# Tail windows of two half blocks in a conditional-sequence kernel: 38 windows become 34, the sort runs in two stages, and the first groups enter the last windows

## The chip, the cores and the metric

One core of one Trainium2 chip. The metric is the device time of one execution in microseconds, as the median of three runs; lower is better. Engines are named as in the profile: PE (TensorE), PEld (its weight loads), DVE (VectorE), ACT (ScalarE), POOL (GpSimd), SP (the queue that issues weight loads).

## What is computed

`x` is [128, 32, 128] in f32: 128 sequences of 32 tokens with 128 features. Each sequence has its own expert in stage 1 (of 8) and its own expert in stage 2 (of 16). Cut to what matters:

```python
x = rotate(x, theta[b], phi[b])                       # 4-element rotation, angles per sequence
h = gelu(x @ Wi[e1[b]] + bi[e1[b]])                   # 128 -> 512
r = h @ Wo[e1[b]] + bo[e1[b]] + x
x = layernorm(r) * gamma[e1[b]] + beta[e1[b]]         # end of stage 1
h = gelu(x @ down_W.T + down_b)                       # 128 -> 32
h = h @ expert_W[e2[b]].T + expert_b[e2[b]] + domain_emb[e2[b]]
x = layernorm(h @ up_W.T + up_b + x) * g2 + b2
U_o, V_o = gram_schmidt(U), gram_schmidt(V)           # 32 columns each, one after the other
basis = U_o @ V_o.T
out = x + strength(mean(x), safety[b]) * (x @ basis @ basis.T[:, :32] @ resp_w.T + resp_b + safety_bias)
```

## The kernel before

**Slots and windows.** The 128 sequences are sorted by their stage-1 expert on the chip. Each expert's run is padded to a multiple of Q = 4 slots, and four slots are one window of 4 x 32 = 128 tokens with one expert. `W = (B + E1 * (Q - 1)) // Q` = 38 windows hold every possible padding. Each window loads its expert's `wi` (256 KB) and `wo` (256 KB) from SP into four buffers each (`NWI = 4`).

**Prologue (0 to 16 us).** DVE makes one-hots, counts, positions; small matmuls turn them into `gi` (rows to gather), `tr` (rotation angles per slot), `ew_i`/`cw_i` (a window's expert and its place in the order of stage 2) and `vecW` (bias, gamma, beta per window). `by_order()` on PE (L936 to L940) makes what stage 2 needs by order; DVE unpacks it at L634 to L641. `gather(k)` on POOL (L264) fetches four windows of `x` by an indirect DMA.

**Main loop.** PE's window `w` is: `to_hidden(w)` (L881: 4 chunks of `wi`, each f32 matmul in two passes), `turn(w - 4)` (L903: transposes a normalized window), every fourth window `x_turn` (L869), `to_tokens(w - 1)` (L890 transposes `x` into the sum, L892 adds `bo`, L895 adds 4 chunks of `wo`). ACT's is `to_order(w - 4)` (L405: times gamma plus beta, into `x1T` at a place read from a register), four Gelus (L418), and at times `turn_a` (L364, L366) or `x_T` (L372). DVE's is `bn_stats` (L648), a shuffle (L652), `bn_aggr` (L655), `turn_b` (L618), `y1` (L667), and then one step of Gram-Schmidt (L671 to L679): windows 0 to 31 carry one of its 32 steps each. POOL's is that step's square root (L276, "gsv") and product (L279), then the window's `ve` and `rstd` (L285, L288), and at `w % 4 == 1` a gather. Within a step, L671 waits for L276, which waits for the shuffle L652, which waits for the last step's L679. Every engine runs its own list strictly in order. PE's `turn(w - 4)` waits for `y1` of that window, which is made in DVE's iteration `w - 1`.

After window 31 DVE makes `Zs`, `in_group` (L702), three-way bf16 splits (`split3`, L506 to L514) of the bias rows and of `rrow`; SP then stores and reloads them.

**Stage 2.** Eight groups of 16 sequences (`NQ = 8`): `down` (L992), `expert` (L1006, L1011), `residual` (L1023), `up` (L1032), statistics on DVE (L748), a power on POOL (L311), `normalize` on ACT (L463), `back` (L1042), gate, response (L1077) and the store (L324). `down`, `expert` and `up` use tiles of 32 columns, one for each of four 32-partition output strips. The five small matrix products `post(1)` to `post(5)` that end Gram-Schmidt lie between the first groups. The stage's first two steps, `t = -2, -1`, hold `down(0)`, `expert(0)`, `down(1)`.

Of the kernel before, what the change touches and what calls it, by code (L numbers as in the profile page):

```python
# [5 lines left out]
def cond_seq_program(nc, x, expert1_col, expert1_row, expert2_col, angles, l1_w,  # L6
# [5 lines left out]
    B, S, D = x.shape  # L12
# [6 lines left out]
    W = (B + E1 * (Q - 1)) // Q  # L19
    NSLOT = W * Q  # L20
    WP = -(-W // 4) * 4
    NP = 128
    NL = 4
    LAG = 5
    NY = 4
    NWI = 4
# [8 lines left out]
    NSB = NB * WB * Q  # L35
    KA = 2
# [8 lines left out]
    for name, n in (("before", B), ("expert", E1), ("before8", E3), ("part3", 1), ("part", 1), ("octet", 1), ("row", 1),  # L45
                    ("windows", WP), ("slots", NSB), ("ident", NP), ("below", A), ("eye32", A), ("third", 3),
                    ("in_group", H), ("win_at", WP), ("in_block", NB), ("in_last", NB), ("unfold", NP)):
        c_at[name] = (c_n, c_n + n)
        c_n += n

    ctx = ExitStack()
    with ctx:
# [15 lines left out]
        def param(name):  # L68
# [10 lines left out]
        xT = sb("xT", [D, NB * WB, NP])  # L79
# [4 lines left out]
        oh16 = sb("oh16", [NP, WP], bf16)  # L84
# [22 lines left out]
        vecW = sb("vecW", [D, IC + 2, W])  # L107
# [56 lines left out]
            tanh_done st_done o_done rrow_a rsp_a rsp_b rsp_c rsp_d rsp_done out_done  # L164
# [19 lines left out]
        UP = [bk[2], bk[4]]  # L184
        Z3 = [bk[5], bk[6]] * (NQ // 2 - 1) + [bk[5], UP[0]]
# [23 lines left out]
        def _(sp):  # L209
# [6 lines left out]
            for w in range(W):  # L216
                sp_load(w)
                e = sp_expert(w)

                if w == 2:  # L220
                    sp.wait_ge(s["xT_done"], 1)
                after(sp, "mm1_done", 2 * (w - NWI + 1))
                ld(sp, wi[:, w % NWI, :], l1_w[:, 0, bass.ds(e, 1), :].rearrange("p o n -> p (o n)"), f"ld_wi{w % NWI}")
                after(sp, "mm2_done", w - NWI + 1)
                ld(sp, wo[:, w % NWI, :], l1_w[:, 1, bass.ds(e, 1), :].rearrange("p o n -> p (o n)"), f"ld_wo{w % NWI}")
                if w == 9:

                    sp.wait_ge(s["dG_done"], 16)
                    ld(sp, dw_dram, dG[:, :], "dwd_done")
                if w == 13:  # L230
                    sp.wait_ge(s["dwd_done"], 16)
                if w in (13, 17, 21, 25):
                    h = (w - 13) // 4
                    ld(sp, dW[A * h:A * h + A, :, :], dw_dram.rearrange("(h n) (a o) -> h a n o", h=H, a=A)[h], "dW_done")

            sp.wait_ge(s["rsp_done"], 2)
            ld(sp, bp_dram, bparts[:, :, :], "bpd_done")
            sp.wait_ge(s["bpd_done"], 16)
            sp.wait_ge(s["pad_zero"], 2)
# [7 lines left out]
        def _(pool):  # L247
# [13 lines left out]
            def gather(k):  # L261

                pool.wait_ge(s["gi_done"], min(k, KA) + 1)
# [9 lines left out]
            for w in range(W + 2):  # L273
# [18 lines left out]
                if w == 3:  # L292
# [48 lines left out]
        def _(act):  # L341
# [8 lines left out]
            act.wait_ge(s["ang_e"], 1)  # L350
# [8 lines left out]
            def turn_a(k):  # L359

                act.wait_ge(s["tr_done"], 1)
# [7 lines left out]
            def x_T(k):  # L369

                act.wait_ge(s["xT_mm"], k + 1)
                act.activation(xT[:, k * WB:(k + 1) * WB, :].rearrange("p w (g t) -> p g w t", g=G),  # L372
                               bk[7][:, :].rearrange("p (g w t) -> p g w t", g=G, w=WB), ACT.Copy).then_inc(s["xT_done"], 1)

            act.wait_ge(s["tr_mm"], 1)
            act.activation(tr[:, :, :].rearrange("p k c -> p (k c)"), bk[2][:, 0:7 * NB], ACT.Copy).then_inc(s["tr_done"], 1)
# [3 lines left out]
            act.activation(vecW[:, 0:IC + 1, :].rearrange("p c w -> p (c w)"), bk[4][:, 0:(IC + 1) * W], ACT.Copy)  # L380
            act.activation(vecW[:, IC + 1, :], bk[4][:, (IC + 1) * W:(IC + 2) * W], ACT.Identity, bias=upb)\
# [15 lines left out]
            act.wait_ge(s["ew_done"], 2)  # L397
            act_load, act_at = window_regs(act, "act", cw_i, SO * (NSLOT - Q))

            def to_order(w):  # L400

                act_load(w)
                at_w = act_at(w)
                act.wait_ge(s["y1T_done"], w + 1)
                act.activation(x1T[:, :, bass.ds(at_w, Q * SO)], T1[:, 0:NP].rearrange("p (g k) -> p g k", g=G),  # L405
                               ACT.Identity, scale=vecW[:, IC, w:w + 1], bias=vecW[:, IC + 1, w:w + 1])\
                   .then_inc(s["x1T_done"], 1)

            for w in range(W + 1):
                if 0 <= w - 4 < W:  # L410
                    to_order(w - 4)
                if w < W:

                    after(act, "mm2_done", w - 1)
                    for c in range(IC):
                        if c % 2 == 0:
                            act.wait_ge(s["mm1_done"], 2 * w + c // 2 + 1)
                        act.activation(hT[:, w % 2, c * NP:(c + 1) * NP], half(w, c),  # L418
                                       ACT.Gelu, bias=vecW[:, c, w:w + 1]).then_inc(s["gelu_done"], 1)
                if w == 0:  # L420
                    turn_a(1)
                if w % WB == 1 and w // WB + 2 < NB:
                    turn_a(w // WB + 2)
                if w % WB == 2 and w // WB + 1 < NB:
                    x_T(w // WB + 1)
                if w == 12:

                    act.wait_ge(s["sorted_done"], 1)
                    act.activation(saf[:, 1, :], saf[:, 2, :], ACT.Tanh, scale=0.5).then_inc(s["saf_a"], 1)
            act.wait_ge(s["hb2_done"], 1)  # L430
# [14 lines left out]
            def keep(i):  # L445
# [3 lines left out]
                act.activation(eo[:, i % 2, :], bk[1][:, 0:H * S], ACT.Copy).then_inc(s["eo_done"], 1)  # L449

            def hidden(i):
                act.wait_ge(s["down_done"], i + 1)
                after(act, "eo_mm", i - 1)
                act.activation(hid[:, i % 2, :], bk[0][:, 0:H * S], ACT.Gelu, bias=db4s[:, :]).then_inc(s["hid_done"], 1)
# [19 lines left out]
            for t in range(-2, NQ):  # L474
                if t >= 1:
                    normalize(t - 1)
                if 0 <= t + 1 < NQ:
                    keep(t + 1)
                if t + 2 < NQ:
                    hidden(t + 2)  # L480
                if t < 1:
                    to_order(W - 1 + t)
                if -1 <= t <= 3:
                    copies(t + 2)
# [4 lines left out]
                if t >= 1:  # L489
                    x2_T(t - 1)  # L490
            z = NQ - 1
# [11 lines left out]
        def _(dve):  # L503
            def split3(k, full, rest, parts):

                dve.tensor_copy(parts[:, 0, :], full).then_inc(s["rsp_a"], 1)  # L506
# [703 lines left out]
```

## Time and profile before

| | |
|---|---|
| median of 3 runs | 152.2 us (151.79 to 152.21) |
| the profiled execution's own time | 151.74 us |
| its span, first to last instruction | 149.9 us |
| PE / PEld / DVE / ACT / POOL busy | 93% / 85% / 74% / 67% / 65% |
| prologue, to the first `to_hidden` | 16.4 us |
| main loop, to the first `up` | 90.5 us |
| stage 2 | 43.0 us |

The 1.84 us between span and time lie outside what the profile shows. A busy PE is not a PE at its peak, as its matmuls overlap; the useful numbers are start-to-start times.

### The profile page before, as it was taken

What the parts mean: (1) busy time and instruction counts of PE and PEld (TensorE: products, weight loads), DVE (VectorE), ACT (ScalarE), POOL (GpSimd) and SP (SyncE); (2) the same over time, 40 slices, a digit from 0 to 9 for tenths busy, and PEclk for the clock granted to TensorE, in tenths of its full rate; (3) what the DMA queues carried; (4) which work ended last, traced back from release to release, by engine and by line L of the source; (5) the groups of instructions that cost most, each with busy time, mean ns of one, the idle gap of its engine ahead of it and who ended that gap; (6) DMA issues with size and microseconds to landing.
All of it is one profiled execution on the core that took longest, in us unless ns stands there. A gap on an engine that the chain in (4) does not pass through costs nothing.

```text
span 149.9 us, 5050 instructions
## 1 busy us (share of the span) xinstructions
PE 139.2 (93%) x1619; PEld 127.3 (85%) x1619; DVE 110.7 (74%) x536; ACT 100.4 (67%) x309; POOL 96.8 (65%) x199
## 2 busy tenths in 40 slices
PE   5699999999799999999999999999999999999940
PEld 1589799999799999999999999999776778889930
DVE  0788387778979789797897989775346767789970
ACT  3043395786686978788696886866577886668620
POOL 7062258897787977879778778333137668788752
PEclk9999999999999999999999999999999999999998
DMA  5759599898989899997996867830000000212133
GB/s 77 259 117 305 214 267 318 231 334 291 353 259 270 283 242 319 278 298 220 258 349 228 273 213 241 279 94 6 4 0 4 4 0 7 77 72 74 70 140 140
DMA packets 18156, 27.99 MB, mean 187 GB/s; under 512 B 6425, under 2 KB 6866, under 8 KB 18130
## 3 DMA queue, kind: packets, MB, share of 16 engines
q1 hardware_dynamic: 16076, 21.90, 45.7%
q0 software_dynamic: 1584, 5.24, 11.3%
q10 hardware_dynamic: 470, 0.53, 1.7%
q8 instruction: 13, 0.21, 0.5%
q14 instruction: 13, 0.11, 0.3%
HBM read 25.02 MB, written 2.65 MB: 185 GB/s over the span
## 4 chain that ended last, share of the span: by engine, by line
PE 49%; POOL 20%; DVE 20%; issue 5%; DMA 2%; ACT 1%; POOLq 1%; SPq 0%; DVEq 0%
POOL gsv L276 10%; PE bank L895 9%; PE bank L881 9%; PE bank L1032 5%; POOL xg L264 3%; PE bank L1077 3%; DVE Z L679 3%; DVE gsv L676 3%; PE bank L1023 2%; DVE Zp L652 2%; POOL rstd L288 2%; DMA ang<-in_angles 2%; PE bank L903 2%; PE bank L1042 2%; PE bank L849 2%
## 5 line engine op out<-in xcount | busy, mean ns | idle before, releaser
L418 ACT ACTIVATE hT<-bank,vecW 128x128 f32<-128x128 f32 x152 | 43.4, 375 | 2.2 <-PE bank L881 2.0
L881 PE MATMUL bank<-xT,wi 128*128 128x128 f32 x304 | 41.7, 281 | 0.9 <-DMA wi<-in_l_w 0.9
L895 PE MATMUL bank<-wo,hT 128*128 128x128 f32 x304 | 42.2, 282 | 0.0
L881 PEld LDWEIGHTS bank<-xT,wi 128*128 128x128 f32 x304 | 38.0, 196 | 2.1 <-DMA wi<-in_l_w 1.3
L895 PEld LDWEIGHTS bank<-wo,hT 128*128 128x128 f32 x304 | 36.9, 192 | 0.4
L276 POOL TENSOR_TENSOR gsv<-Zp,phalf 64x1 f32<-64x1 f32 x32 | 22.8, 713 | 17.4 <-DVE Zp L652 17.2
L405 ACT ACTIVATE x1T<-bank,vecW 128x128 f32 x38 | 17.5, 460 | 18.9 <-PE bank L903 18.7
L288 POOL TENSOR_TENSOR rstd<-ve,mhalf 128x1 f32<-128x1 f32 x38 | 20.9, 551 | 3.2
L618 DVE SCALAR_TENSOR_TENSOR xr<-xg,tr,xr 128x128 f32<-128x128 f32 x40 | 16.5, 426 | 0.9 <-ACT xr L364 0.9
L667 DVE TENSOR_SCALAR y<-bank,mv,rstd 128x128 f32<-128x128 f32 x38 | 15.1, 397 | 0.6 <-POOL rstd L288 0.6
L264 POOL DMA_INDIRECT xg<-in_x,gi x10 | 10.3, 1030 | 7.3 <-DVE gi L579 4.2
L311 POOL TENSOR_TENSOR ln2s<-ln2s,mhalf 128x4 f32<-128x4 f32 x8 | 8.6, 1079 | 9.7 <-DVE ln2s L760 9.7
L748 DVE BATCH_NORM_STATS2 bst<-bank 128x6 f32<-128x128 f32 x32 | 7.1, 285 | 9.4 <-PE bank L1032 9.4
L648 DVE BATCH_NORM_STATS2 bst<-bank 128x6 f32<-128x128 f32 x38 | 10.8, 285 | 3.1 <-PE bank L895 3.1
L463 ACT ACTIVATE y<-bank,ln2s 128x128 f32<-128x128 f32 x32 | 12.0, 460 | 1.0 <-POOL ln2s L314 1.0
L285 POOL TENSOR_SCALAR ve<-mv 128x1 f32<-128x1 f32 x38 | 7.3, 192 | 7.3 <-DVE mv L655 7.3
L671 DVE TENSOR_SCALAR gsv<-gsv 64x1 f32<-64x1 f32 x32 | 4.6, 145 | 9.2 <-POOL gsv L276 6.3
L903 PE MATMUL bank<-cst,y 128*128 128x128 f32 x38 | 10.9, 286 | 0.1
L890 PE MATMUL bank<-cst,xT 128*128 128x128 f32 x38 | 10.4, 273 | 0.0
L324 POOL DMA_INDIRECT out<-x2k,row_i x8 | 8.2, 1026 | 3.3 <-DVE x2k L741 2.0
L679 DVE SCALAR_TENSOR_TENSOR Z<-Zp,gsv,Z 64x64 f32<-64x64 f32 x32 | 8.9, 277 | 1.1
L676 DVE TENSOR_SCALAR gsv<-gsv 64x1 f32<-64x1 f32 x32 | 8.5, 264 | 1.2
(215 smaller groups left out, 262.8 us busy)
## 6 DMA issues: line engine op xcount, KB each, us to landing
wi<-in_l_w SPq DMA_DIRECT2D x38, 256.0 KB, 4.1
wo<-in_l_w SPq DMA_DIRECT2D x38, 256.0 KB, 3.9
prm<-in_params SPq DMA_DIRECT2D x1, 852.5 KB, 6.7
dw_by_batch<-dG SPq DMA_DIRECT2D x1, 512.0 KB, 5.4
dW<-dw_by_batch SPq DMA_DIRECT2D x4, 128.0 KB, 4.9
cst<-in_const_f ACTq DMA_DIRECT2D x1, 193.5 KB, 6.7
cst<-in_const_f ACTq DMA_DIRECT2D x1, 182.0 KB, 2.6
xg<-in_x,gi POOLq DMA_INDIRECT x10, 4.3
```

Source lines behind the costliest of these rows:

```text
L264: pool.indirect_dma_start(xg[:, k, :], None, x_rows, bass.IndirectOffsetOnAxis(gi[:, k:k + 1], 0)).then_inc(s[f"ld_x{k}"], 16)
L276: pool.tensor_tensor(gsv[:, 0:1], Zp[:, w:w + 1], phalf[0:2 * A, :], ALU.pow)\
L288: pool.tensor_tensor(rstd[:, p:p + 1], ve[:, p:p + 1], mhalf[:, 0:1], ALU.pow)\
L405: act.activation(x1T[:, :, bass.ds(at_w, Q * SO)], T1[:, 0:NP].rearrange("p (g k) -> p g k", g=G), ACT.Identity, scale=vecW[:, IC, w:w + 1 ...
L418: act.activation(hT[:, w % 2, c * NP:(c + 1) * NP], half(w, c), ACT.Gelu, bias=vecW[:, c, w:w + 1]).then_inc(s["gelu_done"], 1)
L618: dve.scalar_tensor_tensor(parts4(xr, k % 2)[:, :, o], parts4(xg, k)[:, :, i_], tr[:, k, c:c + 1], parts4(xr, k % 2)[:, :, o], ALU.mult, A ...
L667: dve.tensor_scalar(y1[:, u % NY, :], OT[u % 3][:, 0:NP], mv[:, u % 2, 0:1], rstd[:, u % 2:u % 2 + 1], ALU.subtract, ALU.mult).then_inc(s[ ...
L676: dve.tensor_scalar(gsv[:, 4:5], gsv[:, 1:2], gsv[:, 3:4], gsv[:, 3:4], ALU.mult, ALU.mult)\
L679: dve.scalar_tensor_tensor(Z[:, :], Zp[:, :], gsv[:, 4:5], Z[:, :], ALU.mult, ALU.add)\
L881: last = mm(half(w, c), wi[:, w % NWI, c * D:(c + 1) * D], xT[:, w, :], start=True, stop=True)
L895: last = mm(OT[w % 3][:, 0:NP], hT[:, w % 2, c * NP:(c + 1) * NP], wo[:, w % NWI, c * D:(c + 1) * D], start=False, stop=(c == IC - 1))
L903: pe.transpose(T1[:, 0:NP], y1[:, w % NY, :], ident).then_inc(s["y1T_done"], 1)
```

## The change

- `NF` = 26 full windows are followed by `NH` = 16 half blocks of two sequences; two half blocks share a window, so there are W = 26 + 8 = 34 windows, but LW = 42 weight loads. An expert that does not fit in the first 26 windows continues in half blocks (its remainder padded to 2 instead of 4).
- In a half window the matmuls are of 64 columns: `to_hidden` issues 16 (two halves, each chunk of `wi` in two 64-column tiles) and `to_tokens` 8 plus two for the bias; ACT does 8 Gelus of 64 columns and two `to_order` of 64 columns (the second, `second_half`, after chunk 0's Gelus). DVE and POOL do the same as in a full window.
- `NWI` = 8 weight buffers; SP runs 4 windows ahead at first and up to 8 later.
- The sort has two stages: full windows first; the half blocks' positions follow from some 20 small DVE instructions (`step`) and four more matmuls. `at` gets one more dependent instruction. `vecW` waits for both stages (`ohw_done` 2).
- Order rows, `by_order` and its DVE part go from the prologue into window 3 (PE) and window 4 (DVE); positions of the last three gathers, `row_i` and `saf` into windows 5 and 6; the gather of `dG` on POOL from window 3 to 5. DVE makes `order`, `order_t` and the split of `bo` after `turn_b(0)` instead of before.
- `in_group` (window 10), the splits (one instruction a window, 11 to 15 and 17 to 21), `rrow` (16) and `hb2`/`saf` (22) come ahead on DVE from behind window 31; SP's loads of them go between weight loads.
- `down(0)`, `expert(0)`, `down(1)` and their ACT parts run at the ends of windows W - 3, W - 2, W - 1; stage 2 starts at `t = 0` with `residual(0)`. `post(n)` moves one step later.

```diff
-    W = (B + E1 * (Q - 1)) // Q
+    NF = (B - E1 * (Q - 1)) // Q
+    NH = (B - NF * Q + E1) // 2
+    NH += NH % 2
+    W = NF + NH // 2
+    LW = NF + NH
...
-    NWI = 4
+    NWI = 8
...
+                behind = 4 + max(0, min(NWI - 4, (l - 10) // 4))
+                w = max(window_of(max(0, l - NWI)), window_of(l) - behind)
+                free = (l >= NWI or l >= behind) and w >= 0
...
-                if w == 3:
+                if w == 5:
 
                     pool.wait_ge(s["e2g_done"], 1)
                     pool.indirect_dma_start(dG[:, :], None, dom_w,
...
+                        if w < NF:
+                            act.activation(hT[:, w % 2, c * NP:(c + 1) * NP], half(w, c),
+                                           ACT.Gelu, bias=vecW[:, c, w:w + 1]).then_inc(s["gelu_done"], 1)
+                        else:
+                            for h in range(2):
+                                l, cols = load_of(w, h), slice(h * NP // 2, (h + 1) * NP // 2)
+                                act.activation(hT[:, w % 2, c * NP:(c + 1) * NP][:, cols], half(w, c)[:, cols],
+                                               ACT.Gelu, bias=vecW[:, c, l:l + 1]).then_inc(s["gelu_done"], 1)
...
+                if w == W - 3:
+                    hidden(0)
+                if w == W - 2:
+                    keep(0)
+                if w == W - 1:
+                    hidden(1)
...
+                if w == 4:
+                    dve.wait_ge(s["sorted_mm"], 1)
+                    dve.tensor_copy(e2g_i[:, :], bk[7][:, 200:201]).then_inc(s["e2g_done"], 1)
...
+                    slots_of(1)
+                if w == 6:
+                    dve.wait_ge(s["pos_mm"], 1)
+                    dve.wait_ge(s["tr_done"], 2)
...
-                if w == POST + 1:
+                if 11 <= w <= 15:
                     dve.wait_ge(s["bias_done"], 1)
-                    split3(1, brow[:, :], brest, bparts)
+                    split_step(1, w - 11, brow[:, :], brest, bparts)
...
+                    if w < NF:
+                        last = mm(half(w, c), wi[:, w % NWI, c * D:(c + 1) * D], tokens(w), start=True, stop=True)
+                    else:
+                        for h in range(2):
+                            for j in range(2):
+                                a = c * D + T2 * j
+                                last = mm(half(w, c)[T2 * j:T2 * j + T2, h * T2:(h + 1) * T2],
+                                          wi[:, load_of(w, h) % NWI, a:a + T2], xT[:, 2 * w + h, :], start=True, stop=True)
...
+                    for c in range(IC):
+                        pe.wait_ge(s["gelu_done"], gelus(2 * w - 1) + 2 * (c + 1))
+                        for h in range(2):
+                            l, a = load_of(w, h), c * NP + T2 * h
+                            last = mm(o[T2 * h:T2 * h + T2, 0:NP], hT[:, w % 2, a:a + T2], wo[:, l % NWI, c * D:(c + 1) * D],
+                                      start=False, stop=(c == IC - 1), skip_group_check=True)
...
+                if w == W - 3:
+                    down(0)
+                if w == W - 2:
+                    expert(0)
+                if w == W - 1:
+                    down(1)
```

## Rows read from the trace of the kernel before

**Rows 1.** The page, parts 1 and 4: engines, and the chain that ended last by engine.

```profile
PE 139.2 (93%) x1619; PEld 127.3 (85%) x1619; DVE 110.7 (74%) x536; ACT 100.4 (67%) x309; POOL 96.8 (65%) x199
...
PE 49%; POOL 20%; DVE 20%; issue 5%; DMA 2%; ACT 1%; POOLq 1%; SPq 0%; DVEq 0%
```

**Rows 2.** The chain in order of time: start us, us, what.

```profile
36.35 0.22 DVE Zp L652
...
70.82 0.28 DVE gsv L676
...
72.56 0.33 PE bank L903
...
86.55 0.44 PE bank L869 x4
```

**Rows 3.** DVE's timeline, windows 8 to 11: start, us, engine, line, instruction.

```profile
38.31 0.27 DVE L687 COPY brow<-bank 32x128 f32<-32x128 f32 x1
...
38.72 0.21 DVE L652 STREAM_SHUFFLE Zp<-Z 64x64 f32<-64x64 f32 x1
...
40.89 0.21 DVE L652 STREAM_SHUFFLE Zp<-Z 64x64 f32<-64x64 f32 x1
...
43.66 0.21 DVE L652 STREAM_SHUFFLE Zp<-Z 64x64 f32<-64x64 f32 x1
```

**Rows 4.** PE's timeline, one full window (window 27).

```profile
78.81 1.06 PE L881 MATMUL bank<-xT,wi 128*128 128x128 f32 x8
...
79.98 1.11 PE L895 MATMUL bank<-wo,hT 128*128 128x128 f32 x8
80.93 1.06 PE L881 MATMUL bank<-xT,wi 128*128 128x128 f32 x8
```

**Rows 5.** PE's timeline where 32-column tiles run: first down, then up of stage 2.

```profile
104.48 0.43 PE L992 MATMUL bank<-x1T,prm 128*32 128x128 f32 x8
104.84 0.33 PE L903 MATMUL bank<-cst,y 128*128 128x128 f32 x1
105.01 0.60 PE L1023 MATMUL bank<-cst,x1T 128*128 128x128 f32 x4
...
106.88 1.07 PE L1032 MATMUL bank<-prm,eo 32*32 32x128 f32 x32
107.88 0.24 PE L1006 MATMUL bank<-in_group,brow 128*32 128x128 bf16 x4
```

**Rows 6.** DVE's timeline: end of the prologue, windows 0 to 2.

```profile
10.26 0.23 DVE L506 CAST bo<-prm 24x128 bf16<-24x128 f32 x1
...
11.55 0.21 DVE L612 TENSOR_SCALAR gi<-bank,cst 128x8 int32<-128x8 f32 x1
...
13.71 0.24 DVE L624 TENSOR_SCALAR bo<-bo,cst 24x128 bf16<-24x128 bf16 x1
...
15.39 0.21 DVE L652 STREAM_SHUFFLE Zp<-Z 64x64 f32<-64x64 f32 x1
...
19.55 1.56 DVE L618 SCALAR_TENSOR_TENSOR xr<-xg,tr,xr 128x128 f32<-128x128 f32 x4 [0.40 <-ACT xr L364]
...
22.10 0.22 DVE L652 STREAM_SHUFFLE Zp<-Z 64x64 f32<-64x64 f32 x1
```

**Rows 7.** Timelines at windows 25 and 26: DVE's shuffle and y1, PE's matmuls.

```profile
75.89 0.21 DVE L652 STREAM_SHUFFLE Zp<-Z 64x64 f32<-64x64 f32 x1
...
76.45 0.40 DVE L667 TENSOR_SCALAR y<-bank,mv,rstd 128x128 f32<-128x128 f32 x1
...
76.16 1.16 PE L881 MATMUL bank<-xT,wi 128*128 128x128 f32 x8
```

**Rows 8.** ACT's timeline, one full window.

```profile
80.10 0.46 ACT L405 ACTIVATE x1T<-bank,vecW 128x128 f32 x1 [0.57 <-PE bank L903]
80.46 1.13 ACT L418 ACTIVATE hT<-bank,vecW 128x128 f32<-128x128 f32 x4
```

**Rows 9.** A stretch: busy of PE, PEld, DVE, ACT, POOL; clock, DMA share, GB/s.

```profile
80.00:100.00 20.00, 20.00 (x180) 19.78 (x179) 17.70 (x87) 15.14 (x49) 12.30 (x32) 1.00 0.73 240
```

**Rows 10.** PE's timeline: the longest wait for a weight load (window 10).

```profile
39.94 1.16 PE L881 MATMUL bank<-xT,wi 128*128 128x128 f32 x8 [0.90 <-DMA wi<-in_l_w]
```

More of the change, by code:

```diff
@@ L409, in _ @@
[L409 to L429, printed above, removed]
@@ L453, in hidden @@
                 after(act, "eo_mm", i - 1)
[L454 removed]
+                act.activation(hid[:, i % 2, :], DOWN[i][:, 0:H * S], ACT.Gelu, bias=db4s[:, :]).then_inc(s["hid_done"], 1)
             def normalize(k):
@@ L480, in _ @@
                     hidden(t + 2)
[L481 to L484, printed above, removed]
+                if t <= 2:
+                    copies(t + 1)
+                if t == 3:
+                    copies(5)
                 if t >= 4:
@@ L846, in _ @@
+            pe.wait_ge(s["ew_done"], 1)
+            pe.wait_ge(s["rest_step"], 15)
+            mm(bk[5][0:1, 128:128 + LP - NF], const("part", E1), ohw[0:E1, 0, NF:LP], start=True, stop=True)
+            mm(bk[5][0:1, 192:192 + NH], rest[0:E1, 12:13], ohw[0:E1, 0, NF:LW], start=True, stop=True)\
+                .then_inc(s["ew_mm"], 1)
             pe.wait_ge(s["ld_prm"], 16)
@@ L1085, in strength @@
                    start=True, stop=True).then_inc(s["st_mm"], 1)
-            for t in range(-2, NQ):
-                if t >= 0:
-                    up(t)
-                if 0 <= t + 1 < NQ:
+            x_turn(0)
+            keep_busy(2)
+            pe.wait_ge(s["tr_done"], 1)
+            pe.wait_ge(s["gi_done"], KA + 1)
+            for w in range(W + 1):
+                if w < W:
+                    to_hidden(w)
+                if 0 <= w - 4 < W:
+                    turn(w - 4)
+                if w % WB == 2 and w // WB + 1 < NB:
+                    x_turn(w // WB + 1)
+                if w == 1:
+                    pe.wait_ge(s["vec_done"], 1)
+                    pe.wait_ge(s["oh16_done"], 1)
+                    pe.wait_ge(s["bo24_done"], 3)
+                if w == 2:
+                    pe.wait_ge(s["ew_done"], 3)
+                if w == 3:
+                    pe.wait_ge(s["z_done"], 1)
+                if 0 <= w - 1 < W:
+                    to_tokens(w - 1)
+                if w == 3:
+                    pe.wait_ge(s["xT_done"], 2)
+                    pe.wait_ge(s["place_done"], KA + 2)
+                    mm(bk[7][0:NSB - NSF, 0:7], place[:, NSF:NSB], ang[:, 6:13], start=True, stop=True).then_inc(s["slot_mm"], 1)
+                    by_order()
+                if w == 5:
+                    pe.wait_ge(s["of_slot_done"], 2)
+                    mm(bk[7][:, 64:64 + 7 * (NB - KF)], const("unfold", NSB - NSF),
+                       of_last[0:NSB - NSF, KF:NB, :].rearrange("p k c -> p (k c)"), start=True, stop=True)\
+                        .then_inc(s["tr_mm"], 1)
+                    rows_out()
+                if w == 7:
+                    bias_rows()
+                if w == W - 3:
[4 more added lines that the diff above has]
+                    down(1)
+            residual(0)
+            turn(W - 3)
+            for t in range(NQ):
+                up(t)
+                if t < 2:
+                    turn(W - 2 + t)
+                if t + 1 < NQ:
                     expert(t + 1)
```

533 lines of the change are left out of this document (324 added, 209 removed).

## The prediction

> **What bounds the kernel now.** I read the page first: PE is busy 93% of the span, and the chain that ended last is half PE, a fifth POOL and a fifth DVE [rows 1]. A share does not say what one window fewer is worth, so I read the chain in order of time. Until 72 us it runs through POOL and DVE (the Gram-Schmidt step, with POOL's gathers in it), from 72.56 on it is PE for some 30 us [rows 2]. So two loops run side by side, nearly equally fast.
>
> The DVE/POOL loop: shuffle to shuffle is 40.89 - 38.72 = 2.17 us; in the window whose square root sits behind a gather it is 43.66 - 40.89 = 2.77, so a gather costs 0.60. How strict this loop is shows at window 8: one small copy of 0.27 us (`brow`) stands there between the step's last instruction and the next shuffle. The shuffle before it lies at 36.35 in the chain, the one after it at 38.72, which is 2.37 instead of 2.17 [rows 2, 3]. A 0.27 us copy costs 0.20 us, all of it on the path.
>
> The PE loop: 80.93 - 78.81 = 2.12 us a window [rows 4], plus 0.44 for `x_turn` every fourth [rows 2]. Four windows cost PE 8.92 us and DVE/POOL 3 x 2.17 + 2.77 = 9.28. PE starts ahead and is caught up at 72 us. From there the two keep step, until no step of Gram-Schmidt is left.
>
> **The change, part by part.** I follow time markers and compare the start of `up(0)`, 106.88 us before [rows 5]; what follows it is the same work in nearly the same order.
>
> *Start of the loop.* On DVE, `at` needs one more dependent instruction before `place_t`: 0.18 us by the spacing of its neighbours, so the gather and everything to `turn_b(0)` is 0.18 late. After `turn_b(0)` (the next instruction began at 13.71, now at 13.9) DVE now does what it did while it waited for the gather: the `full`/`at` steps 0.55, `order` and `order_t` 0.5, ids and `ew_i`/`cw_i` 1.05, the `bo` split 1.3 (10.26 to 11.55), then as before `bo24` 0.9 and Z 0.2. Without the 0.6 us of unpacking, which moves to window 4, the first shuffle comes at about 18.1 instead of 15.39 [rows 6]. But before, window 0 on DVE ended with a wait for `rows_out` and window 1 waited for ACT's `turn_a(1)`: from the first to the third shuffle took 22.10 - 15.39 = 6.7 us. After: 1.9 (the step alone), 0.15, `turn_b(1)` 1.5 and the step's end 1.05, so the third shuffle comes at 18.1 + 4.6 = 22.7: +0.6. On PE the longer sort and the missing `by_order` cancel within 0.3 us. Both ends of this term: 0 and +1.5.
>
> *Windows 3 to 6.* DVE's unpacking plus `slots_of(1)` stand in window 4 before the shuffle: eight instructions at 0.07 to 0.25 apart, +0.73. POOL's `dG` gather leaves window 3 (-0.60) and joins the gather of window 5: there it adds its full 1.06, so net +0.47. The three instructions of window 6 lie under that POOL delay. `by_order` adds 1.1 us to PE, which has the time. At the eighth shuffle DVE is 0.6 + 0.73 + 0.47 = 1.8 us late.
>
> *Windows 10 to 22.* Thirteen windows get small DVE instructions, all after the step. A cast of 0.21 us costs 0.14 and a subtraction of 0.28 costs 0.21, by the window-8 measure. Those of windows 13, 17 and 21 cost nothing, as the next square root waits for a gather. The rest: `in_group` 0.14, then 0.13, 0.21, 0.21, 0.14, 0.20, 0.21, 0.14, 0.20, 0.14 = 1.7 us. Before, these stood behind window 31 and cost nothing, since PE was the bound there. DVE is 3.5 us late by window 23. Both ends: 0 (if PE were the bound) and 3.5.
>
> *PE behind DVE.* `to_hidden(26)` began at 76.16. Now `turn(22)` must wait for `y1(22)`, made 0.96 after shuffle 25 (75.89 and 76.45 + 0.40 before, 3.5 later now), so at 80.4. `to_hidden(26)` stands before `turn(22)` and takes 1.0: it starts at 79.4, +3.2 [rows 7].
>
> *A half window on PE.* No 64-column tile is in the trace. The bounds are full overlap of the two column tiles (the same streaming as a full window) and none (twice the streaming). The nearest rows are the 32-column tiles. `up` issues 32 passes of 128 columns in 107.88 - 106.88 = 1.00 us, where one after the other at 0.11 each they would take 3.5; four tiles overlapped fully would take 0.88. `down`'s 8 passes take 0.36 (104.48 to 104.84) where fully overlapped they would take 0.22 [rows 5]. So tiles overlap, with 0.12 to 0.15 us for entering and leaving. I take `to_hidden` 1.0, `turn` 0.17 (it follows tiles, as at 104.84 to 105.01), transpose 0.11, bias 0.08, `to_tokens` 1.0 and 0.1 of a second entry: 2.45 us. Lower end 2.2, upper end without overlap 0.89 x 2 + 0.95 x 2 + 0.4 = 4.1.
>
> *A half window on ACT.* Four Gelus take 1.13 us, 0.252 apart, and `to_order` 0.36 [rows 8]. The column part of a Gelu I take from wider copies as about 0.05 us for 64 columns, so 0.20 each: 8 x 0.20 + 2 x 0.31 + 0.1 for registers and the wait between the two = 2.3 us. That is just under PE's 2.45. The Trainium skill (ScalarE: Activation LUTs, What ACT_TABLE_LOAD costs) puts the fixed part of such an instruction higher: about 280 ns with a bias pointer plus 0.833 ns a column, less 93 ns of overlap. For 64 columns that would be 0.24 us each, an ACT window of 2.6 (two pointers in `to_order`), and a sum 1.2 us worse over eight windows. The trace's spacing at 128 columns, 0.252 instead of that rule's 0.294, decides for the lower value.
>
> *The end of the loop.* From `to_hidden(26)` to `to_hidden(33)`: 7 x 2.45 + 0.44 (`x_turn(8)`) + 0.36 (`down(0)`) + 0.55 (`expert(0)`) = 18.5, so 97.9. Then `to_hidden(33)` 1.0, `turn` 0.17, `to_tokens(32)` 1.25, `down(1)` 0.36, `turn` 0.17, `to_tokens(33)` 1.25, `residual(0)` 0.5, `turn` 0.17: `up(0)` at 102.8. Before, 104.48 to 106.88 went to these first groups with PE partly waiting on ACT; now they are 1.3 us of PE work inside the loop. ACT's 1.0 us for them falls in windows where it waits for PE.
>
> *Stage 2.* `up(1)` can start 0.7 us sooner after `up(0)`, but `residual(2)` waits for `normalize(0)`, which hangs on `up(0)` alone, and from the third group on PE is the bound with unchanged work. I count 0, bounds -0.5 and +0.3.
>
> **Sum.** 102.8 - 106.88 = -4.1 us on the profiled execution: 151.74 - 4.1 = 147.6. That execution lies 0.46 below the median of the runs, so on the median's scale 152.2 - 4.1 = 148.1 us.
>
> *Weights.* The loop must now move 42 x 0.524 = 22 MB, 2.1 MB more, in some 5 us less; with gathers (2.4 MB) and `dG` it is 26 MB in the 87 us from 10 to 97. That is 299 GB/s. From 80 to 100 us the queues moved 240 GB/s at a share of 0.73 [rows 9], so 329 at full share. 91% load leaves it just possible, with eight buffers to smooth it; Before, one load in window 10 came 0.90 us late [rows 10].
>
> **Rivals.**
> 1. *Slower: half windows are costly.* Eight Gelus, two `to_order` and tile changes make a half window 3.1 us: 152.2 - 4.1 + 8 x 0.65 = 153.3. The point of decision is 2.45 + 4.1/8 = 2.96 us a window. For it: no such tile was measured, and ACT's margin is 0.15 us. Against: the 32-column tiles do overlap [rows 5]. The Trainium skill (TensorEngine Tiling, Key Properties) says that a change of tiling mode drains the engine; by a drain of 0.15 us at each of four changes a half window would be about 2.7. In the trace a transpose after tiles is followed by the next matmul 0.17 later instead of 0.11, so 0.06 is in my sum for each change [rows 5]. Chance 0.18, two thirds of it beyond the point of decision.
> 2. *Weight loads come late* in the last windows: 2 to 3 us of PE waits, 150.6. For it: 91% load. Against: eight buffers. Chance 0.15.
> 3. *The small DVE work is hidden* after all, with PE the bound: `to_hidden(26)` at 77.3 instead of 79.4, 146.0. Against it stands the 2.37 us window. Chance 0.13.
> 4. *The forecast*, 146.8 to 149.6: chance 0.50. The last 0.04 is for anything else.
>
> Range for 8 in 10: 145.6 to 152.4; the forecast's own 146.8 to 149.6. This kernel's measurement tells 0.3%, about 0.46 us, from no change. Faster: 0.50 + 0.13 + 0.14 and a part of rival 1, 0.80. Within 0.3%: 0.06. Slower: 0.14.
>
> **What would show it.** Shuffle spacing of 2.3 to 2.4 us in windows 11 to 22; PE waiting for `y1` there; `to_hidden` spacing near 2.45 in windows 26 to 33 with ACT nearly full; `up(0)` near 103. Wrong if the last windows are 3 us apart, if PE waits there on `wi`, or if the shuffles keep 2.17.

## The result, and the profile after

| | before | after |
|---|---|---|
| median | 152.06 us (151.79 to 152.21, 4 runs) | 154.14 us (153.23 to 154.64, 4 runs) |
| ratio | | 1.0132, interval 1.0072 to 1.0191 |
| the profiled execution's own time, its span | 151.74, 149.9 | 153.23, 151.0 |
| `to_hidden(26)` starts | 76.16 | 79.92 |
| `up(0)` starts | 106.88 | 107.92 |
| from there to the end of the span | 43.0 | 43.1 |

Ratios, here and below, are taken from runs in the chip's fast state, while the medians hold every run, so a ratio is not quite the quotient of two medians.

The change makes the kernel 1.3% slower; 148.1 us and a gain were forecast, so sign and range are both missed. The medians are 2.08 us apart. The spans of the four runs have a median of 151.45 us, against 150.1 in 66 runs of the kernel before, so 1.35 us of the loss lies inside the span. The rest lies outside it: time less span is 2.23 to 2.93 us in the four runs of the change, and 1.75 to 1.89 in all 66 of the kernel before. Why is open; what follows explains the part inside. Against the forecast the profiled execution is 153.23 - 147.6 = 5.6 us late, and 107.92 - 102.8 = 5.1 of that is there when `up(0)` starts. Where, shows in PE's timeline of the changed kernel over the half windows (L1033 is their `to_hidden`, L1178 is `up`; columns as in [rows 4], and in brackets the idle time before the instruction and what ended it):

```profile
79.92 1.15 PE L1033 MATMUL bank<-xT,wi 128*64 128x64 f32 x32
...
85.22 1.10 PE L1033 MATMUL bank<-xT,wi 128*64 128x64 f32 x32
86.25 0.33 PE L1069 MATMUL bank<-cst,y 128*128 128x128 f32 x1
...
86.61 0.24 PE L1055 MATMUL bank<-bo,oh 128*64 128x128 bf16 x2
86.69 1.04 PE L1061 MATMUL bank<-wo,hT 128*64 128x128 f32 x16
87.57 1.10 PE L1033 MATMUL bank<-xT,wi 128*64 128x64 f32 x32
...
91.69 1.15 PE L1033 MATMUL bank<-xT,wi 128*64 128x64 f32 x32 [1.61 <-issue]
...
96.09 1.15 PE L1033 MATMUL bank<-xT,wi 128*64 128x64 f32 x32 [1.39 <-issue]
...
99.54 1.15 PE L1033 MATMUL bank<-xT,wi 128*64 128x64 f32 x32 [0.52 <-issue]
...
107.92 1.08 PE L1178 MATMUL bank<-prm,eo 32*32 32x128 f32 x32
```

An undisturbed half window is 87.57 - 85.22 = 2.35 us. Windows 30, 31 and 32 begin with 1.61 + 1.39 + 0.52 = 3.5 us of idle PE. The brackets say "issue", that is, nothing that the view could name. The landing times name it for two of the three: `wi(37)`, issued at 91.39, took 4.6 us to land, and window 31 starts at 96.09; `wi(39)`, issued at 93.56, took 5.9 us, and window 32 starts at 99.54. For `wi(35)` the trace has no landing. Why the loads went out so late, SP's timeline of the same kernel shows (the weight loads come in pairs, `wi(l)` then `wo(l)`; the last line is `wi(41)`):

```profile
79.65 0.34 SPq L185 DMA_DIRECT2D wi<-in_l_w  x1
80.18 0.33 SPq L185 DMA_DIRECT2D wo<-in_l_w  x1
80.75 0.33 SPq L185 DMA_DIRECT2D wi<-in_l_w  x1
83.05 0.33 SPq L185 DMA_DIRECT2D wo<-in_l_w  x1
83.61 0.33 SPq L185 DMA_DIRECT2D wi<-in_l_w  x1
85.56 0.33 SPq L185 DMA_DIRECT2D wo<-in_l_w  x1
85.94 2.62 SPq L185 DMA_DIRECT2D rb<-rsp  x3
88.81 0.38 SPq L185 DMA_DIRECT2D wi<-in_l_w  x1
...
96.06 0.73 SPq L185 DMA_DIRECT2D wi<-in_l_w  x1
```

`wi(35)`, which window 30 needs, is the line at 88.81. Its buffer was free when `to_hidden(26)` ended, at about 81.0. But on SP's list it stands behind `wo(34)`, whose gate asks for `to_tokens(26)`; that ended at about 85.4, and `wo(34)` went out at 85.56. Then came three loads of one row of 128 bf16 values each (`rb3`, which before stood behind all weight loads), 2.62 us for the three. So a load that could have gone at 81.0 went at 88.81: 4.6 us of it behind gates (that of `wo(33)`, then that of `wo(34)`), 3.2 with `rb3`. Meanwhile the queues ran dry, and then had everything to do at once. The windows view shows it (columns as in [rows 9]):

```profile
15.00:35.00 20.00, 19.60 (x155) 18.41 (x154) 15.51 (x83) 13.13 (x41) 12.64 (x24) 1.00 0.74 240
...
60.00:80.00 20.00, 19.48 (x167) 18.30 (x168) 17.17 (x94) 15.09 (x49) 14.74 (x35) 1.00 1.09 300
...
86.00:88.00 2.00, 2.00 (x48) 1.77 (x44) 1.78 (x10) 1.75 (x9) 1.44 (x5) 1.00 0.57 168
88.00:90.00 2.00, 2.00 (x44) 1.61 (x38) 1.77 (x10) 1.74 (x9) 1.44 (x5) 1.00 0.08 16
90.00:92.00 2.00, 0.39 (x12) 0.34 (x12) 1.62 (x10) 1.05 (x6) 1.44 (x5) 1.00 0.92 286
...
96.00:102.00 6.00, 5.39 (x112) 4.41 (x112) 1.59 (x8) 3.75 (x16) 1.93 (x5) 1.00 0.94 321
```

A mean over 80 to 100 us, such as [rows 9], would have shown a share of 0.82 here and hidden both halves. The Trainium skill (Perfetto Trace Analysis, What "DMA-bound" means) keeps a full DMA engine apart from a full issuing sequencer, whose track is then solid with slices. The trace agrees for the 2.62 us of `rb3`, with the queues at 0.08 right behind. In the 4.6 us behind the gates SP's track is mostly empty.

The DVE side went as forecast to within 0.4 us. Its timeline, at the markers of the forecast (the shuffles of windows 2 and 7, the third and the eighth; those of windows 12 and 13, with one of the small instructions ahead of the first; that of window 23):

```profile
22.89 0.21 DVE L786 STREAM_SHUFFLE Zp<-Z 64x64 f32<-64x64 f32 x1
...
36.32 0.21 DVE L786 STREAM_SHUFFLE Zp<-Z 64x64 f32<-64x64 f32 x1
...
47.89 0.21 DVE L585 CAST bparts<-brow 32x128 bf16<-32x128 f32 x1
...
48.24 0.21 DVE L786 STREAM_SHUFFLE Zp<-Z 64x64 f32<-64x64 f32 x1
...
50.62 0.21 DVE L786 STREAM_SHUFFLE Zp<-Z 64x64 f32<-64x64 f32 x1
...
75.37 0.21 DVE L786 STREAM_SHUFFLE Zp<-Z 64x64 f32<-64x64 f32 x1
```

And ACT's eight Gelus of one half window, for the four of [rows 8]:

```profile
86.97 1.73 ACT L518 ACTIVATE hT<-bank,vecW 128x64 f32<-128x64 f32 x8
```

### The profile page after: what moved, and what is told of

The parts are those of the page before. It is cut to its first block, busy times and chain, and to the rows that moved or that the text cites. A ratio compares the mean times of both kernels' runs of the same rounds, so it can differ in the third digit from the quotient of the medians.

```text
span 151.0 us, 5407 instructions
## 1 busy us (share of the span) xinstructions
PE 135.6 (90%) x1809; PEld 119.4 (79%) x1809; DVE 108.5 (72%) x546; ACT 100.1 (66%) x327; POOL 93.6 (62%) x190
## 4 chain that ended last, share of the span: by engine, by line
PE 37%; DVE 23%; POOL 21%; issue 8%; DMA 4%; ACT 3%; POOLq 1%; ACTq 0%; DVEq 0%
POOL gsv L311 12%; PE bank L1033 6%; PE bank L1178 5%; POOL xg L299 4%; PE bank L1061 3%; DVE gsv L810 3%; PE bank L1223 3%; DVE Zp L786 3%; PE bank L1169 2%; DMA xg<-in_x,gi 2%; PE bank L1069 2%; PE bank L1188 2%; PE bank L1155 2%; DVE Z L813 2%; PE bank L1050 2%
## 5 line engine op out<-in xcount | busy, mean ns | idle before, releaser
L513 ACT ACTIVATE hT<-bank,vecW 128x128 f32<-128x128 f32 x104 | 29.6, 371 | 2.7 <-PE bank L1028 2.6
L1028 PE MATMUL bank<-xT,wi 128*128 128x128 f32 x208 | 29.5, 289 | 0.5 <-DMA wi<-in_l_w 0.5
L1050 PE MATMUL bank<-wo,hT 128*128 128x128 f32 x208 | 29.1, 283 | 0.0
L1028 PEld LDWEIGHTS bank<-xT,wi 128*128 128x128 f32 x208 | 26.8, 203 | 1.5 <-issue 0.8
L1050 PEld LDWEIGHTS bank<-wo,hT 128*128 128x128 f32 x208 | 25.5, 194 | 0.3
L440 ACT ACTIVATE x1T<-bank,vecW 128x128 f32<-128x128 f32 x26 | 11.9, 458 | 16.6 <-PE bank L1069 16.4
L518 ACT ACTIVATE hT<-bank,vecW 128x64 f32<-128x64 f32 x64 | 14.4, 337 | 0.0
L1033 PE MATMUL bank<-xT,wi 128*64 128x64 f32 x256 | 9.1, 224 | 3.5 <-issue 3.5
L1033 PEld LDWEIGHTS bank<-xT,wi 128*64 128x64 f32 x256 | 8.3, 138 | 4.5 <-issue 4.2
L805 DVE TENSOR_SCALAR gsv<-gsv 64x1 f32<-64x1 f32 x32 | 4.7, 146 | 9.3 <-POOL gsv L311 6.4
```

The lines of the kernel that those rows point to most:

```text
L440: act.activation(x1T[:, :, w * Q * SO:(w + 1) * Q * SO].rearrange("p g (h t) -> p h g t", h=2), T1[:, 0:NP].rearrange("p (h g t) -> p h g ...
L518: act.activation(hT[:, w % 2, c * NP:(c + 1) * NP][:, cols], half(w, c)[:, cols], ACT.Gelu, bias=vecW[:, c, l:l + 1]).then_inc(s["gelu_don ...
L1028: last = mm(half(w, c), wi[:, w % NWI, c * D:(c + 1) * D], tokens(w), start=True, stop=True)
L1033: last = mm(half(w, c)[T2 * j:T2 * j + T2, h * T2:(h + 1) * T2], wi[:, load_of(w, h) % NWI, a:a + T2], xT[:, 2 * w + h, :], start=True, st ...
L1050: last = mm(o[:, 0:NP], hT[:, w % 2, c * NP:(c + 1) * NP], wo[:, w % NWI, c * D:(c + 1) * D], start=False, stop=(c == IC - 1))
```

## The experiments

Two questions: what makes the last loads late (bytes, the `rb3` loads, SP's order, the number of buffers), and whether the DVE terms are real. Comparison runs of the kernel before gave medians of 151.65 to 152.07.

| kernel | median us | ratio to before (interval) | PE's waits for `wi` in windows 28 to 33 | `up(0)` |
|---|---|---|---|---|
| the change | 154.14 | 1.0132 (1.0072 to 1.0191) | 3.5 | 107.92 |
| 1 `rb3` last | 152.08 | 0.9976 (0.9938 to 1.0013) | 1.9 | 106.76 |
| 2 a quarter of the bytes | 151.30 | 0.9937 (0.9890 to 0.9984) | 1.04 | 105.85 |
| 3 both | 149.93 | 0.9854 (0.9766 to 0.9942) | 0 | 104.51 |
| 4 earlier lead, `rb3` last | 152.05 | 1.0029 (0.9993 to 1.0065) | 2.1 | 106.62 |
| 5 SP's order alone | 150.26 | 0.9895 (0.9840 to 0.9950) | 0.2 | 104.61 |
| 6 SP's order, `rb3` last | 149.73 | 0.9886 (0.9842 to 0.9929) | 0 | 106.07 |
| 7 four buffers | 187.58 | 1.2368 (1.2296 to 1.2441) | 3.0 to 5.7 each | 142.89 |
| 8 before, with small DVE work | 153.44 | 1.0079 (1.0048 to 1.0110) | | 108.06 |
| 9 small DVE work regrouped | 153.87 | 1.018 (1.011 to 1.025) | 3.3 | 107.63 |
| 10 regrouped, order, `rb3` last | 150.41 | 0.9859 (0.9798 to 0.9921) | 0.6 | 105.41 |
| 11 regrouped, lead, `rb3`, `dG` | 150.59 | 0.9919 (0.9892 to 0.9945) | 1.29 | 104.84 |
| 12 the same and SP's order | 147.96 | 0.9761 (0.9730 to 0.9792) | 0 | 102.72 |

`up(0)` and the waits are those of the profiled execution. That of kernel 6 (151.15 us) was among the longer of its six, 1.4 above their median. In kernels 6 and 10 PE is also idle for 0.52 and 0.34 us within window 30, ahead of the last 4 of its 32 matmuls. Both `wi` loads are waited for at the start of a window and the code has no gate at that place, so this is not a wait for `wi`, and it is not counted as one; its cause is open.

**1. `rb3` last.**

```diff
-                if l == 34:
-                    sp.wait_ge(s["rsp_done"], 3)
-                    for j in range(3):
-                        ld(sp, rb3[j:j + 1, :], rsp[0:1, j, :], "rb3_done")
```

(the same lines stand behind the loop over the loads)

> The kernel after, with the three small loads of rb3 (2.62 us of SP's time between the weight loads 34 and 35) put back behind all weight loads. Theory A (SP's list is what makes the weights of windows 30 to 32 late; PE lost 1.6 + 1.4 + 0.5 us there): SP issues load 35 about 2.6 us earlier, the waits of windows 30 to 32 shrink to under 1 us together, time 2.6 to 3.5 us under the kernel after, 150.6 to 151.5. Rival B (the queues are full anyway, 8 half windows want 8.4 MB): the waits stay within 0.5 us of what they were, time 153.7 to 154.5.

2.06 us better. On SP's list `wi(35)` now goes out right behind `wo(34)`, but that one still waits for its gate. SP's timeline of this kernel, from `wo(33)` on:

```profile
83.30 0.33 SPq L185 DMA_DIRECT2D wo<-in_l_w  x1
83.86 0.34 SPq L185 DMA_DIRECT2D wi<-in_l_w  x1
85.81 0.33 SPq L185 DMA_DIRECT2D wo<-in_l_w  x1
86.38 0.33 SPq L185 DMA_DIRECT2D wi<-in_l_w  x1
```

Two waits stay, 0.89 in window 30 and 1.03 in window 32, with the queues at 0.89 to 0.98 in stretches of 4 us from 84 to 96. The `wi` loads that end them were issued at 86.38 and 91.70 and took 4.8 and 6.6 us to land. So `rb3` is one cause, not the only one.

**2 and 3. Fewer bytes.** The half blocks load only 64 KB of each `wi` and `wo`, so three quarters of their weights are left out.

```diff
+                n = IC * D if l < NF else D
-                ld(sp, wi[:, l % NWI, :], l1_w[:, 0, bass.ds(e, 1), :]...
+                ld(sp, wi[:, l % NWI, 0:n], l1_w[:, 0, bass.ds(e, 1), 0:n]...
```

> The kernel after, where the loads of the half blocks (26 to 41) bring only a quarter of the columns (64 KB instead of 256 KB each); the half windows compute with old weights in the rest. Number and order of the loads are the same. Theory A: PE still waits in window 30 for the load that SP issues only at 88.8, but only for its short landing (about 1 us), and not in 31 and 32: 2.5 to 3 us under the kernel after. Rival B (bytes): all waits go, 3.5 to 4 us under it.

> Both edits: rb3's loads at the end of SP's list, and only a quarter of each half block's weights (the rest of the half windows' weights is old data). No wait for weights should be left in windows 26 to 33. Theory A: within 0.7 us of the run with rb3 moved alone. Rival B: 3 us or more under that run. What remains against the kernel before is then the cost of everything but the weight loads: I expect 150.0 to 150.6.

Bytes matter: with `rb3` in place they are worth 2.8 us and leave one wait, in window 31 and not in window 30 as expected; with `rb3` last too no wait is left, and they are worth 152.08 - 149.93 = 2.15 us, which neither theory had (0.7 at most, or 3 and more). But the order of SP's list is the same in these kernels, so they can't tell "too many bytes" from "the same bytes, asked for too late": a load that takes a quarter of the time hides a late issue as well. Kernel 3 also tells what the rest of the loop takes with no wait: `up(0)` at 104.51, not 102.8.

**4. An earlier lead.** If the total of bytes is the limit, loading ahead earlier, while the queues have room, must help.

```diff
-                behind = 4 + max(0, min(NWI - 4, (l - 10) // 4))
+                behind = 4 + max(0, min(NWI - 4, (l - 4) // 2))
```

> rb3's loads at the end of SP's list, and SP's lead grows from 4 to 8 windows between loads 4 and 12 instead of between 10 and 26, so that transfers run in the stretch from 15 to 40 us where the queues of the kernel after had a share of only 0.67 to 0.9. Bytes theory: the two waits of 0.9 and 1.0 us left in windows 30 and 32 of the run with rb3 moved alone go, time within 0.6 us of the run with quarter loads: 149.9 to 150.6. If instead the early burst holds up the gathers of x, the first windows get later and the time is 151 or more.

No gain over kernel 1. The queues' share even fell to 0.77 and 0.61 in 80 to 88 us, and the waits stayed, in windows 31 and 32. The expected 149.9 to 150.6 was missed. By then the limit is a gate, not the queues: the theory of the bytes alone falls.

**5 and 6. SP's order.** From load 32 on, `wi(l)` is issued ahead of `wo(l - 2)`.

```diff
+                pend.append((l, e, w, free))
+                while len(pend) > (2 if 32 <= l < LW - 1 else 0):
+                    m, em, wm, fm = pend.pop(0)
-                if free:
-                    sp.wait_ge(s["mm2_done"], w + 1)
-                ld(sp, wo[:, l % NWI, :], ...
+                    if fm:
+                        sp.wait_ge(s["mm2_done"], wm + 1)
+                    ld(sp, wo[:, m % NWI, :], ...
```

> The changed kernel with rb3's three small loads behind all weight loads, and with one more edit: from load 32 on, SP issues wi(l) before wo(l-2) instead of before wo(l), so no wi stands behind a gate that asks for a late to_tokens. Theory A (SP's in-order list holds the last wi loads behind wo's gates): the two waits of PE for wi in windows 30 and 32 (0.89 and 1.03 us with the rb3 edit alone) shrink to under 0.4 us together; up(0) at about 105.3, time 150.4 to 150.9. Theory B (the queues' total bytes are the limit at the end): the waits keep their sum of 1.9 us, and some go over to wo; time 152.0 as with the rb3 edit alone.

> The changed kernel with only SP's order changed (from load 32 on wi(l) ahead of wo(l-2)); rb3's three small loads stay after load 34. Theory A (the waits come from wo's gates and the rb3 loads, both on SP's in-order list): PE's waits for wi fall from 3.5 us to about 1.5, since the 2.6 us of the rb3 loads still stand before the last seven loads; time 151.6 to 152.2. Rival (the order alone is the whole cause): waits under 0.5 us, 149.8. Rival (the rb3 loads alone are the cause, the order helps only when they are gone): waits stay near 3.5 us, 153.5.

With nothing but this edit, and `rb3` still in the midst, the change goes from 154.14 to 150.26, and from slower than before to faster. SP's timeline of kernel 5 (order alone), up to `wi(35)`:

```profile
79.69 1.95 SPq L185 DMA_DIRECT2D wi<-in_l_w  x3
81.83 0.33 SPq L185 DMA_DIRECT2D wo<-in_l_w  x1
82.21 2.44 SPq L185 DMA_DIRECT2D rb<-rsp  x3
84.90 0.38 SPq L185 DMA_DIRECT2D wi<-in_l_w  x1
```

The `rb3` loads take as long as before, but `wi(35)` goes at 84.90 instead of 88.81, and PE's windows 30 to 32 show it:

```profile
89.98 1.10 PE L1037 MATMUL bank<-xT,wi 128*64 128x64 f32 x32
...
92.77 0.63 PE L1037 MATMUL bank<-xT,wi 128*64 128x64 f32 x16
...
96.22 1.15 PE L1037 MATMUL bank<-xT,wi 128*64 128x64 f32 x32 [0.19 <-issue]
```

The expectation for the order alone was 151.6 to 152.2: the gates weigh more than I thought, and `rb3` less (150.26 against 149.73, with intervals that overlap), once the `wi` loads no longer wait behind a gate. The gains don't add: `rb3` 2.06 alone and order 3.9 alone give 4.4 together.

**7. Four buffers**, as before (`NWI = 4`).

> The kernel after with four weight buffers of each kind instead of eight, as before the change. A half window needs two loads, so the lead is two windows there. Theory A and B both expect PE to wait in most half windows: 8 windows at about 3.6 us (two loads, 1.05 MB at 300 GB/s) instead of 2.35 plus the waits of after, 157 to 161 us. If it is near 154, buffers are not what carries the half windows.

Far worse than the 157 to 161 us of either theory, and by the same gates. `wi(31)`, for window 28, has its buffer free at about 81.5, when `to_hidden(26)` ends. On SP's list it stands behind `wo(30)`, whose gate is `to_tokens(26)`; that ends at 89.27, `wo(30)` goes out at 89.45 and `wi(31)` at 90.02. It takes 2.9 us to land, and window 28 starts at 92.98. `to_tokens(26)` comes after `to_hidden(27)` on PE, so the load is issued only when nothing else is left for PE to do. That order was not mended with four buffers, so how much of the 187.58 us is the order and how much the missing buffers is open. Window 28 starts after an idle 3.71 us with its 32 matmuls at 1.97 us instead of 1.15, and from then on the granted clock is low, 0.65 and 0.59 as means (the last two lines; 0.5 is the 1.2 GHz level). PE's timeline, then the windows view:

```profile
86.70 1.15 PE L1033 MATMUL bank<-xT,wi 128*64 128x64 f32 x32 [3.31 <-issue]
...
92.98 1.97 PE L1033 MATMUL bank<-xT,wi 128*64 128x64 f32 x32 [3.71 <-issue]
```

```profile
60.00:90.00 30.00, 25.45 (x269) 23.53 (x267) 23.66 (x125) 21.28 (x72) 20.21 (x48) 1.00 0.80 226
90.00:120.00 30.00, 14.09 (x160) 11.78 (x160) 6.69 (x34) 7.28 (x31) 5.86 (x16) 0.65 0.41 129
120.00:140.00 20.00, 13.72 (x196) 11.17 (x198) 2.12 (x11) 6.29 (x26) 1.99 (x5) 0.59 0.34 112
```

**8. The small DVE work in the kernel before**: `in_group`, the splits and `hb2` put into windows 10 to 22, as in the change, nothing else.

```diff
-                if w == POST + 1:
+                if 11 <= w <= 15:
                     dve.wait_ge(s["bias_done"], 1)
-                    split3(1, brow[:, :], brest, bparts)
+                    split_step(1, w - 11, brow[:, :], brest, bparts)
```

> The kernel before with one part of the change alone: in_group in window 10, the splits one instruction a window in 11 to 15 and 17 to 21, rrow in 16, hb2 and saf in 22 on DVE. Theory (each such instruction costs its length less 0.07 us on the Gram-Schmidt loop, except behind a gather): shuffles 1.6 to 1.8 us later by window 23, PE caught up by DVE earlier, time +1.0 to +1.7 us over the kernel before. Rival (PE is the bound, DVE has room): within 0.3 us of before.

+1.5 us in the medians (153.44 against 151.96). Outside the windows with a gather its shuffles are 2.31 to 2.38 apart, and from the one of window 10 to that of window 23 it takes 72.72 - 40.39 = 32.33 us where the kernel before takes 71.54 - 40.89 = 30.65: +1.68, where the forecast had 1.7. The changed kernel takes the same 32.33.

**9 and 10. The small work regrouped** in the changed kernel, into windows 5, 9, 13, 17, 21 (where the next square root waits for a gather) and 32.

```diff
-                if 11 <= w <= 15:
-                    dve.wait_ge(s["bias_done"], 1)
-                    split_step(1, w - 11, brow[:, :], brest, bparts)
-                if w == 16:
+                for n in {9: (0, 1), 13: (2, 3, 4)}.get(w, ()):
+                    dve.wait_ge(s["bias_done"], 1)
+                    split_step(1, n, brow[:, :], brest, bparts)
+                if w == 17:
```

> The kernel after with the small DVE instructions regrouped into windows whose next square root waits for a gather anyway: in_group in window 5, splits in 9, 13, 17 and 21 (two or three at a time), rrow in 17, hb2 and saf in 32. If each of them cost its length less 0.07 us on the Gram-Schmidt loop, to_hidden(26) comes 1.2 to 1.7 us earlier. Whether the time follows is the second question: if weight loads set the end of the loop, less than half of it arrives there (153.3 to 154.0); if not, all of it (152.4 to 152.9).

> The changed kernel with rb3's loads last, SP's order changed, and the small DVE instructions moved into windows 5, 9, 13, 17, 21 and 32. With the loads as delivered in the changed kernel that regrouping gained nothing (153.87). Theory: the 1.5 us that the small instructions cost is real and was hidden by the waits for weights; with the loads on time it shows: 149.73 - 1.5 = 148.2, range 147.9 to 148.7. Rival (the small instructions cost nothing here, and the best kernel of the study owes its last 1.8 us to SP's earlier lead and the later dG gather): 149.4 to 149.8.

Neither gave its gain. In 9, windows 10 to 22 do take 74.85 - 43.90 = 30.95 us instead of 32.33. But this execution was 0.9 behind at window 10 (its first shuffle 0.4 later, the rest in the instructions now in windows 5 and 9), so window 23 came only 0.5 earlier; and PE gave that back in waits for `wi` (3.3 us, now spread over windows 28 to 32). In 10 there is still a wait of 0.64 us, ahead of window 28 at 85.55. It is for `wi(31)`, which goes out at 77.38, ahead of the part of the list whose order was mended, and takes 8.1 us to land, where the median of the change is 5.4; the queues are at a share of 1.10 from 60 to 80 us and 1.05 from 80 to 96, after 0.75 from 15 to 35. My expectation (148.2) fell: the gain on DVE did not show while a load was late.

**11 and 12. All edits**: regrouped, `rb3` last, the earlier lead of kernel 4, `dG` gathered in POOL's window 6 instead of 5; and 12 has SP's order too.

> The early lead and rb3 at the end, the small DVE instructions regrouped as in e4, and the gather of dG on POOL in window 6 instead of window 5 (there it cost 1.06 us behind another gather, alone in a window it should cost 0.6). Theory: 1.4 + 0.4 us under e6, so 148.1 to 148.8, with to_hidden(26) at about 78.2. If the weight loads are what is left, it stays above 149.3.

> The kernel that so far was the best of the studied (rb3's loads last, SP's lead growing to eight windows early, small DVE instructions grouped into the windows whose square root waits for a gather, dG gathered in window 6; 150.6 us, one wait of 1.29 us for wi in window 32) with SP issuing wi(l) before wo(l-2) from load 32 on. Theory A (wo's gates hold wi): the wait of 1.29 us goes, up(0) at 103.6 instead of 104.8, time 149.3 to 149.6. Theory B (total bytes): the wait stays or moves to wo, time 150.4 to 150.9.

11 missed its 148.1 to 148.8, with one wait of 1.29 us left. 12 is the best kernel of the study: 147.96 us, 2.4% under the kernel before, `up(0)` at 102.72. The wait that 11 had is gone, as expected, but the kernel is 1.3 us under the 149.3 to 149.6 that were expected; 0.5 of that is in the part outside the span, whose median is 1.93 us here and 2.48 in 11. Kernel 12 differs from kernel 10 by the earlier lead and `dG` alone. Its queues, at 15 to 35, 60 to 80 and 80 to 96 us:

```profile
15.00:35.00 20.00, 19.00 (x153) 17.52 (x152) 16.60 (x89) 13.23 (x41) 12.73 (x26) 1.00 0.88 302
...
60.00:80.00 20.00, 19.58 (x192) 18.70 (x192) 17.49 (x90) 15.18 (x49) 15.82 (x38) 1.00 0.98 304
80.00:96.00 16.00, 15.84 (x325) 13.79 (x324) 12.27 (x66) 13.98 (x59) 10.65 (x28) 1.00 0.94 318
```

The early stretch, which the change leaves at 240 GB/s, moves 302, and in none of these stretches do the queues reach a share of 1. The lead alone gave nothing (kernel 4), where the last gates stood in their old order. The two edits together take 150.41 to 147.96 us. With SP's order mended no run has one of them without the other, but DVE's timelines show a part of `dG`: from the shuffle of window 6 to that of window 8 it takes 37.81 - 32.79 = 5.02 us here and the same in 11, against 38.83 - 33.11 = 5.72 in 10, and the lead leaves this stretch as it is (5.87 in kernel 4, 5.88 in kernel 1). So the later `dG` gives 0.7 us on the DVE loop.

## Why the prediction was wrong

The step that failed is the paragraph on the weights, which counted 0, and with it rival 2, which named the wait that came, but gave a load of 91% as its only cause, sized it at 2 to 3 us and set "eight buffers" against it. It asked whether the queues can move the bytes, and never followed SP's list as it had followed DVE's and PE's. Two things on that list were to be seen in the code: `wo(l)` with its gate on `to_tokens` stands ahead of `wi(l + 1)`, and in half windows two loads fall to one window, so that the seven `wi` loads from `wi(35)` on come due in four windows; and `rb3`'s loads, which before took 2.41 us on SP behind the last weight load, are moved ahead of seven pairs. Shown: order alone takes the waits from 3.5 to 0.2 us (kernel 5), and the time from 154.14 to 150.26.

The other steps, in the prediction's order:

- *Start of the loop*: third shuffle forecast 22.7, was 22.89. That is near by luck. The terms as listed add up to 13.9 + 3.4 + 0.9 + 0.2 = 18.4 for the first shuffle where the prediction has 18.1; the shuffle came at 17.69. From there to the third it took 5.2 us, not 4.6. *Windows 3 to 6*: eighth shuffle forecast 1.8 late, was 36.32 instead of 34.17, so 2.15 late.
- *Windows 10 to 22*: 1.7 forecast, 1.68 measured (kernel 8). Shuffle spacing 2.31 to 2.38, as named; rival 3 (the work is hidden) falls. The shuffle of window 23 was to be 3.5 late and was 75.37 - 71.54 = 3.8 late.
- *PE behind DVE*: `to_hidden(26)` at 79.4, was 79.92.
- *A half window on PE*: 2.45 forecast, 2.35 measured where nothing else stands in the window. *On ACT*: eight Gelus 1.73 us, 0.197 apart to the 0.20 forecast. Rival 1 (3.1 us a half window, 153.3 us) falls, although its time was the nearest; the slower result has another cause. The tiles do overlap: 32 passes on 64-column tiles take 1.10 to 1.15 us where 8 on the whole array take 1.06 [rows 4]. The Trainium skill (TensorEngine Tiling, Key Properties) says that different tiles work in parallel, and the trace agrees; of the drain that it names for a change of mode, at most a tenth of a us per change shows here.
- *The end of the loop*: 18.5 us from `to_hidden(26)` to `to_hidden(33)`; it took 22.7, of it 3.5 waits, so 0.7 was missing. In kernel 3, with no waits, it is 99.19 - 80.16 = 19.0. A term is missing from the sum: an `x_turn` stands in window 26 and another in window 30 (four transposes at 81.17, four more at 92.94), and one was counted. With 0.44 for the second the sum is 18.9; the seven windows, at 2.45 instead of 2.35, were counted 0.7 too long, and about as much stands elsewhere in them. From `to_hidden(33)` to `up(0)` 4.9 forecast, 5.3 measured, with and without waits for `wi`: from the start of `residual(0)` to that of the `turn` behind it PE takes 107.69 - 106.89 = 0.8 instead of 0.5, as that `turn` needs ACT's `to_order`, which ends at 107.54.
- *Stage 2*: unchanged, 43.1 to 43.0, as forecast.
- *The scale*: 0.4 us of the miss lies outside the span, 2.23 against 1.84. The forecast took this part for unchanged. It stays at 1.75 to 1.89 us in every run of the kernel before and of kernels 7 and 8, which have four buffers, and is between 1.76 and 2.94 in the kernels with eight; why is open.

So without late weights the forecast would have been off by some 2 us (kernel 5: 150.26 to 148.1) and had the right sign: the sum of 0.5, 0.7, 0.4 at the markers and 0.4 outside the span.

The prediction's other number for the weights was wrong as well: 240 GB/s at a share of 0.73 was stretched to 329 at full share. In the changed kernel a share of 1.09 goes with 300 GB/s at 60 to 80 us, and in kernel 10 a share of 1.05 with 367 at 80 to 96 us. The one has gathers in it, the other hardly any; that this is why was not tried.

## What to carry to other kernels

A queue that issues loads is an in-order engine like the others: write out its list with the gate of each entry, and ask of each load when its buffer was free and what gated entry stands ahead of it; an average of GB/s can't show this. Where two buffers are freed at different points of a window, don't let the later-freed one stand ahead of the next early-freed one. Small loads that are moved "between" big ones cost the queue their issue time, here 0.6 to 0.9 us each, and a gain upstream shows only when the supply downstream has room for it.

## What the hardware showed that was not expected

- Three loads of one partition's 256 bytes each took SP 1.86 to 2.62 us over the traces of all kernels, where most 256 KB loads of 128 partitions take 0.33 to issue. That is not for full queues: in the kernel before they took 2.41 us, where the mean DMA share is 0.04 from 100 to 106 us.
- The share of the DMA queues isn't a scale for GB/s: 1.09 at 300, 1.05 at 367.
- With PE idle for 3.3 and then 3.7 us in succession (kernel 7), the granted clock went to its lower level and, with such a wait ahead of each following half window, stayed mostly there: 1.97 us for the same 32 matmuls.
